# The way into a second attention, reordered: values before scores, half groups, turns, and a filler for TensorE

## What was changed

The second normalisation gets its own function: the first half's rows are normalised between the third and the fourth add, and ScalarE takes the second root after the high parts of the first half. `keep_busy` puts 20 matmuls whose result is not used before the first half's transposes and 6 after them. The values of batch 1 are projected before the first score. Logits are made in two groups of three matmuls in slots 0 and 2, keys are turned in halves in slots 4 and 8, the second memory product moves from slot 12 to 18, and the turning of the logits, now one of the turns, from slot 10 to 22, with VectorE's copy of them. The features of the keys of batch 1 are made by GpSimd ahead of low parts 4 and 5; ScalarE's share of the features is moved behind the logits and, for the last four, to slot 10.

```diff
+        def norm_vector_second(dve):
+            def add(r):
+                dve.wait_ge(s_out0, r + 1)
+                rows = X[:, 2 * r:2 * r + 2, :]
+                nc.vector.tensor_tensor(rows, bank[r][:, :].rearrange("p (t d) -> p t d", t=2), rows,
+                                        ALU.add).then_inc(s_out0_added, 1)
+                dve.wait_ge(s_out0_added, r + 1)
+                norm_stats(dve, 2 * r)
+                norm_stats(dve, 2 * r + 1)
+
+            add(0)
+            add(1)
+            norm_variance(dve, 1, 0)
+            add(2)
+            norm_rows(dve, 1, 0)
+            add(3)
+            norm_variance(dve, 1, 1)
+            norm_lo(dve, 1, 0)
+            norm_rows(dve, 1, 1)
...
             rotate(7)
+            feature(1)
             low_part(6)
             low_part(7)
-            feature(1)
+            feature(2)
+            feature(3)
             low_part(4)
             low_part(5)
-            feature(2)
-            feature(3)
...
+        def keep_busy(pe, count):
+
+            pe.wait_ge(s_l1_w, 3)
+            for n in range(count):
+                nc.tensor.matmul(bank[4][:, :], R1["w_hi"][:, 0, 0, 0:P], R1["w_hi"][:, 1, :, :].rearrange("p c d -> p (c d)"),
+                                 start=True, stop=True)
+
-        def l1_turn_keys(pe, b):
+        def l1_turn_keys(pe, b, r):
...
-            for tt in range(QT):
+            for tt in (2 * r, 2 * r + 1):
...
             project_values(1)
             project(3)
-            return project_values
+            project_values(2)
+            project_values(3)
...
             copy_values(3)
-            l1_lower(act, 2)
-            l1_lower(act, 3)
...
-        MIX_TURNS = {10: [("keyed", 0)], 12: [("keyed", 1)], 66: [("memory", 0), ("memory", 1)], 68: [("memory", 2), ("memory", 3)], 70: [("mixed", 0)],
+        MIX_TURNS = {10: [("keyed", 0)], 18: [("keyed", 1)], 22: [("logits", 0)], 66: [("memory", 0), ("memory", 1)], 68: [("memory", 2), ("memory", 3)], 70: [("mixed", 0)],
...
+            def front_work(pe, n, part):
+                if n in (0, 2):
+                    mix1_logits(pe, n // 2, part)
+                if n in (4, 8):
+                    l1_turn_keys(pe, n // 4 - 1, part)
+
             pe.wait_ge(s_values, QT)
             for n in range(0, SLOTS, 2):
                 t = n - LAG_T
                 if n == LAG_T - 1:
                     pe.wait_ge(s_k_rows, 4)
-                if n == LAG_T + 1:
-                    pe.wait_ge(s_lg, 1)
                 if 0 <= t < TILES:
                     turned(t)
                 if n < TILES:
                     score(2 * n)
                     score(2 * n + 1)
+                front_work(pe, n, 0)
...
-                if n == 10:
-                    l1_turn_keys(pe, 1)
-                    mix1_turn_logits(pe)
+                front_work(pe, n, 1)
...
-                if n in (0, 2):
-                    project_values(2 + n // 2)
-                if n in (4, 6):
-                    mix1_logits(pe, (n - 4) // 2)
-                if n == 8:
-                    l1_turn_keys(pe, 0)
...
                 if n == 0:
                     mix1_logits_turned_out(act)
                     nc.scalar.activation(L1a["gate"], L1a["gate"], ACT.Exp, scale=-1.0).then_inc(s_gates, 1)
-                    l1_lower(act, 4)
-                    l1_lower(act, 5)
+                    l1_lower(act, 2)
+                    l1_copy_keys(act, 0)
+                    l1_lower(act, 3)
                 if n == LAG_MAX + 1:
-                    l1_copy_keys(act, 0)
                     l1_copy_keys(act, 1)
-                    l1_lower(act, 6)
-                    l1_lower(act, 7)
+                    for i in range(4, CHUNKS):
+                        l1_lower(act, i)
...
                 if n == 11:
                     l1_mask_memory(dve, 0)
-                if n == 13:
+                if n == 19:
                     l1_mask_memory(dve, 1)
                     mix_gates(dve)
                     mix1_fill(dve)
+                if n == 23:
                     mix1_logits_out(dve)
...
             mix0_tensor(pe)
+            keep_busy(pe, 20)
             norm_tensor(pe, 1, 0)
-            project_values = l1_tensor_project(pe)
-            l1_attend_tensor(pe, project_values)
+            keep_busy(pe, 6)
+            l1_tensor_project(pe)
+            l1_attend_tensor(pe)
```

More of the change, by code:

```diff
@@ L128, in norm_lo, with norm_stats, norm_vector_first @@
                                         ALU.subtract).then_inc(s_xnl, 1)
-        def norm_vector(dve, n):
+        def norm_stats(dve, t):
+            nc.vector.bn_stats(stats[:, t, :], X[:, t, :]).then_inc(s_stats, 1)
+        def norm_vector_first(dve):
             for h in range(BATCH):
[L132 to L153, removed]
@@ L155, in norm_scalar @@
-        def norm_scalar(act, n):
-            for h in range(BATCH):
+                dve.wait_ge(s_x[h], 16)
+                for t in range(QT * h, QT * (h + 1)):
+                    norm_stats(dve, t)
+            norm_variance(dve, 0, 0)
+            norm_variance(dve, 0, 1)
+            norm_rows(dve, 0, 0)
+            norm_rows(dve, 0, 1)
+            norm_lo(dve, 0, 0)
+        def norm_vector_second(dve):
[16 more added lines that the diff above has]
+            norm_rows(dve, 1, 1)
@@ L157, in norm_scalar @@
+        def norm_scalar(act, n, halves=range(BATCH)):
+            for h in halves:
                 tiles = slice(QT * h, QT * (h + 1))
@@ L1046, in l1_turn_keys @@
                 pe.wait_ge(s_values, NT)
-            for tt in range(QT):
+            for tt in (2 * r, 2 * r + 1):
                 for m in range(KC):
-                    mm = nc.tensor.transpose(keys_bank[b][tt // 2][:, ((tt % 2) * KC + m) * P:((tt % 2) * KC + m + 1) * P],
+                    mm = nc.tensor.transpose(keys_bank[b][r][:, ((tt % 2) * KC + m) * P:((tt % 2) * KC + m + 1) * P],
                                              L1a["k_feat"][:, KC * b + m, tt * P:(tt + 1) * P], ident[:, :])
-                if tt % 2:
-                    mm.then_inc(s_kT, 1)
+            mm.then_inc(s_kT, 1)
         def l1_memory(pe, b):
@@ L1253, in turn_used @@
                 pe.wait_ge(s_att, j + 1)
+            elif old == "logits":
+                pe.wait_ge(s_lg, 1)
             elif old == "keyed":
@@ L1310, in l1_attend_loads, with l1_attend_tensor @@
                 max_load(sp, q)
-        def l1_attend_tensor(pe, project_values):
+        def l1_attend_tensor(pe):
             pairs, values, z, row_max, pT = R1["pairs"], L1a["values"], L1b["z"], L1b["row_max"], L1p["pT"]
@@ L1398, in l1_attend_tensor @@
                         l1_memory(pe, i)
+                    elif kind == "logits":
+                        mix1_turn_logits(pe)
                     elif kind == "memory":
@@ L1696, in mix1_pool, with mix1_logits @@
             chunk(FC - 1, last=True)
-        def mix1_logits(pe, x):
-            if x == 0:
+        def mix1_logits(pe, x, part):
+            if x == 0 and part == 0:
                 pe.wait_ge(s_m1_router, 3)
@@ L1702, in mix1_logits @@
             half = slice(x * SEQ, (x + 1) * SEQ)
[L1703 to L1709, removed]
+            terms = [(M1[ws][:, c, :], xs[:, c, half]) for ws, xs in
+                     (("router_hi", xnT_hi), ("router_lo", xnT_hi), ("router_hi", xnT_lo)) for c in range(KC)]
+            for k in range(3 * part, 3 * part + 3):
+                mm = nc.tensor.matmul(bank[5 + x][:, :], *terms[k], start=(k == 0), stop=(k == 5))
+            if part:
+                mm.then_inc(s_lgT_ps, 1)
         def mix1_logits_turned_out(act):
@@ L1718, in mix1_turn_logits @@
             pe.wait_ge(s_lgT, 2)
+            turn_free(pe, "logits", 0)
             for t in range(NT):
-                mm = nc.tensor.transpose(bank[7][:, t * E1:(t + 1) * E1], logits_turned[:, t * P:(t + 1) * P],
+                mm = nc.tensor.transpose(turn_bank("logits", 0)[:, t * E1:(t + 1) * E1], logits_turned[:, t * P:(t + 1) * P],
                                          ident[0:E1, 0:E1])
@@ L1847, in mix1_logits_out @@
             nc.vector.tensor_copy(L1d["logit"][:, :, 0:E1],
-                                  bank[7][:, 0:NT * E1].rearrange("p (t e) -> p t e", t=NT)).then_inc(s_lg, 1)
+                                  turn_bank("logits", 0)[:, 0:NT * E1].rearrange("p (t e) -> p t e", t=NT)).then_inc(s_lg, 1)
         def mix1_choose(dve):
@@ L1986, in _ @@
             mix0_scalar(act)
-            norm_scalar(act, 1)
+            norm_scalar(act, 1, halves=(0,))
             norm_hi(act, 1, 0)
+            norm_scalar(act, 1, halves=(1,))
             norm_hi(act, 1, 1)
@@ L1996, in _ @@
         def _(dve):
-            norm_vector(dve, 0)
+            norm_vector_first(dve)
             norm_lo(dve, 0, 1)
@@ L2021, in _ @@
             mix0_vector(dve)
-            norm_vector(dve, 1)
+            norm_vector_second(dve)
             l1_vector_project(dve)
```

## The program it belongs to

```python
x = L0_attn_x
xn = _layernorm(x, axis=-1)
x = x + _L0_attn_ref(xn, ...) + _L0_ffn_ref(xn, ...)      # causal attention; 16 experts
xn = _layernorm(x, axis=-1)
x = x + _L1_attn_ref(xn, ...) + _L1_ffn_ref(xn, ...)

def _L1_attn_ref(hidden_states, Wq, Wk, Wv, Wo, gate):    # 16 heads of 16
    q, k, v = (hidden_states @ w.T for w in (Wq, Wk, Wv))
    q = q * cos + rotate_half(q) * sin
    k = k * cos + rotate_half(k) * sin
    q, k, v = (split_heads(q), split_heads(k), split_heads(v))
    k_feat = jax.nn.elu(k) + 1.0
    memory = jnp.einsum('bhsd,bhse->bhde', k_feat, v)
    norm_term = k_feat.sum(axis=2)
    q_feat = jax.nn.elu(q) + 1.0
    mem_out = jnp.einsum('bhsd,bhde->bhse', q_feat, memory)
    mem_out = mem_out / jnp.einsum('bhsd,bhd->bhs', q_feat, norm_term)[..., None]
    scores = jnp.einsum('bhqd,bhkd->bhqk', q, k) * scale
    attn = jnp.einsum('bhqk,bhkd->bhqd', jax.nn.softmax(scores, axis=-1), v)
    g = jax.nn.sigmoid(gate)
    combined = g * mem_out + (1.0 - g) * attn
    return combined.transpose(0, 2, 1, 3).reshape(B, S, H) @ Wo.T

def _L1_ffn_ref(x, gate_w, ...):                          # 8 experts, top 2
    router_logits = x_flat @ gate_w.T
    ...
```

## The kernel as it stood

| | us |
|---|---|
| time, median of 3 | 731.74 (731.68 to 737.22) |
| the profiled execution | 733.25, span 731.2 |
| TensorE matmuls busy | 680.4 (93%) |
| VectorE busy | 462.2 (63%) |
| ScalarE busy | 377.8 (52%) |
| GpSimd busy | 336.9 (46%) |

### Profiler output for the unedited kernel

How to read it: one execution, slowest core, us unless ns; L and a number is a source line. 1 busy time by engine, 2 the same in 40 slices (tenths; PEclk the granted TensorE clock), 3 DMA queues, 4 the chain that set the end, 5 groups by cost and what they waited for, 6 DMA issues and landing times.

```text
span 731.2 us, 12558 instructions
## 1 busy us (share of the span) xinstructions
PE 680.4 (93%) x3762; PEld 525.0 (72%) x3762; DVE 462.2 (63%) x1143; ACT 377.8 (52%) x778; POOL 336.9 (46%) x410
## 2 busy tenths in 40 slices
PE   3989999999999999999999999688899998999996
PEld 2778888988888888888977666565344345877775
DVE  6566667575666767577465785776789875233333
ACT  2456556464655646466154664167577784222221
POOL 4666582265733565244132448095110000577773
PEclk9999999999999999999899999799999999999998
DMA  6100110010100300000015661033454103133321
GB/s 221 50 15 30 30 48 12 1 44 17 58 0 0 109 2 0 0 0 1 0 29 188 206 210 54 0 63 56 83 82 66 25 23 89 49 94 106 94 82 57
DMA packets 24100, 41.99 MB, mean 57 GB/s; under 512 B 5976, under 2 KB 12888, under 8 KB 24048
## 3 DMA queue, kind: packets, MB, share of 16 engines
q1 hardware_dynamic: 24048, 41.41, 20.4%
HBM read 33.89 MB, written 1.15 MB: 48 GB/s over the span
## 4 chain that ended last, share of the span: by engine, by line
PE 54%; issue 14%; DVE 12%; POOL 9%; ACT 7%; SPq 3%; DMA 2%; POOLq 1%; DVEq 0%; ACTq 0%
PE bank L332 9%; PE bank L684 4%; PE bank L1732 3%; PE bank L1356 3%; POOL rarena L1665 3%; DVE bank L406 3%; ACT rarena L384 3%; PE bank L1776 3%; PE bank L1336 2%; DVE farena L1460 2%; PE bank L294 2%; PE bank L263 2%; PE bank L676 2%; PE bank L677 2%; PE bank L280 2%
## 5 line engine op out<-in xcount | busy, mean ns | idle before, releaser
L499 POOL TENSOR_TENSOR farena<-farena,small 128x128 f32<-128x128 f32 (+3 forms) x128 | 91.6, 722 | 171.5 <-DVE small L427 169.1
L361 ACT ACTIVATE farena<-bank,small 128x128 f32<-128x128 f32 (+3 forms) x128 | 67.6, 528 | 108.6 <-DVE small L406 107.8
L1460 DVE TENSOR_REDUCE farena<-bank 128x1 f32<-128x512 f32 x128 | 80.3, 684 | 15.0 <-PE bank L1336 14.8
L332 PE MATMUL bank<-xnT_hi,rarena 128*128 128x512 f32 x256 | 84.0, 411 | 1.5 <-DVE xnT_lo L125 1.4
L1431 ACT ACTIVATE farena<-bank 128x1024 f32<-128x1024 f32 x64 | 63.1, 1022 | 26.0 <-PE bank L1324 25.8
L354 ACT ACTIVATE rarena<-bank 128x512 fp32r<-128x512 f32 (+3 forms) x128 | 55.7, 436 | 39.1 <-PE bank L294 38.7
L413 DVE TENSOR_TENSOR rarena<-bank,rarena 128x512 fp32r<-128x512 f32 (+3 forms) x128 | 62.2, 486 | 4.9 <-ACT rarena L354 4.3
L406 DVE CUSTOM_DVE_ANT_0 bank<-bank,mask 128x128 f32<-128x128 f32 (+3 forms) x128 | 62.9, 491 | 1.4 <-PE bank L310 0.6
L438 DVE SCALAR_TENSOR_TENSOR rarena<-bank,small,rarena 128x512 fp32r<-128x512 f32 x64 | 47.6, 745 | 22.6 <-ACT rarena L384 22.6
L1732 PE MATMUL bank<-xnT_hi,rarena 128*128 128x512 f32 x176 | 54.9, 403 | 3.0 <-DVE farena L1592 1.5
L1879 DVE TENSOR_TENSOR farena<-bank,farena 128x512 f32<-128x512 f32 x22 | 15.2, 692 | 66.8 <-PE bank L1732 66.8
(11 more groups left out here) (210 smaller groups left out, 1782.0 us busy)
## 6 DMA issues: line engine op xcount, KB each, us to landing
rarena<-routed SPq DMA_DIRECT2D x20, 512.0 KB, 4.2
rarena<-rarena SPq DMA_DIRECT2D x96, 64.0 KB, 2.3
farena<-in_m_chunk SPq DMA_DIRECT2D x33, 128.0 KB, 2.1
farena<-in_w_qk SPq DMA_DIRECT2D x16, 256.0 KB, 2.6
farena<-in_m_expert SPq DMA_DIRECT2D x16, 192.0 KB, 2.4
farena<-in_w_v SPq DMA_DIRECT2D x4, 512.0 KB, 3.2
farena<-in_w_o SPq DMA_DIRECT2D x4, 512.0 KB, 3.4
X<-in_x SPq DMA_DIRECT2D x2, 512.0 KB, 4.6
```

Source lines behind the costliest of these rows:

```text
L332: mm = nc.tensor.matmul(out, lhs, rhs, start=(m == 0), stop=(m == len(terms) - 1))
L361: nc.scalar.activation(prob[:, uu % 4, tri(i):tri(i) + w], score_bank[i % 2][:, 0:w], ACT.Exp, bias=neg_max[:, i:i + 1], scale=-1.0, accum ...
L499: nc.gpsimd.tensor_tensor(p, p, row_inv[:, uu % 2, i:i + 1].broadcast_to((P, (i + 1) * P)), ALU.mult).then_inc(s_prob, 1)
L1460: nc.vector.tensor_reduce(L1b["row_max"][:, q % 2, i, 2 * (n // QT % 2) + j:2 * (n // QT % 2) + j + 1], turn_bank("score", 2 * n + j), X_AXIS,
```

## A guess before measuring

No engine is full: a chain passes between VectorE, TensorE, ScalarE and GpSimd, with TensorE losing time to waits and low clock. 8 - 2.1 - 0.7 - 1 = 4 us, plus 1.5 us of clock, about 5.7 us: 726 us, range 721 to 731.

## Measured

The kernel now needs 1.2% less time.

The changed kernel was timed three times, each time beside the kernel before:

| set | changed, median us | before, median us | ratio, 95% interval |
|---|---|---|---|
| first | 725.11 (722.38 to 730.62) | 732.03 | 0.9883 [0.9845, 0.992] |
| second | 728.86 (723.16 to 729.98) | 733.93 | 0.991 [0.9872, 0.9948] |
| third | 725.99 (722.06 to 730.34) | 733.23 | 0.991 [0.9878, 0.9942] |

The account below looks back on a forecast made before the run.

Parts of the forecast that it names:

- The normalisation: start and clock: Before the first projection: start 1.3 us earlier, twelve matmuls in 3.2 instead of about 5 us; together some 3 us.
- The values ahead of the scores: Before the first score: batch 1's values (3.2 us) fill TensorE's wait for the pairs; scores start near 484.5, not 486.92.
- Half groups and slot 14: First score slots: half groups keep VectorE's maxima fed; slot 14 starts near 508 instead of 516.14, 8 us sooner.
- late first exponential: In the score slots: ScalarE's four lowerings in a row ahead of the first exponential take back about 1 us.
- less slow clock around slot 14: Score slots around slot 14: TensorE spends less time at the low clock, a gain of 1.5 us.

Follow-up runs that it names:

- front alone: The changed kernel with the old normalisation and without the 26 filler matmuls; 730.5 us, ratio 0.9956 [0.9934, 0.9979] to the kernel before.

## Afterwards

### Why the prediction was right, and which of its steps missed

**The main cause.** The change makes the kernel 5 to 7 us faster (ratio 0.991 [0.9878, 0.9942] in the last of three sets) because TensorE's work comes sooner in the first score slots. Counted from the end of layer 0, the slot of the second turned scores, slot 14, starts 9.4 us sooner (51.48 instead of 60.91 us): 3.3 us of it are there at the first score, from the new normalisation and its fillers, and 6.2 us are gained between the two, where the values of batch 1 no longer stand between the scores, other work is laid out in smaller pieces, and some is put off. Most of that is lost again to TensorE's clock and to the work put off: at the last turned scores 1.7 us were left in the slowest execution and 8.0 us in a faster one. Behind them every kernel with the new front gains 1.70 us more. The new front alone took 730.5 us and the new normalisation with its fillers alone 731.2 us, beside 733.6 us before; the ratios 0.9956 and 0.9977 multiply to 0.9933. What the clock costs is shown by six filler matmuls in slot 6, which do nothing else: they brought the front alone from 730.5 to 726.4 us and the whole change from 726.0 to 721.9 us. With the front alone the time at the lower level of the clock had grown from 27.8 to 40.8 us.

**The predicted time** of 726 us, 5.7 us below before, lies among the three medians of 725.1, 728.9 and 726.0 us. That it came so near is in part luck: a gain of 1.5 us from the clock was in truth a loss, the gain at slot 14 was larger than forecast, and a gain of 1.70 us behind the last turned scores had no term at all.

**The normalisation: start and clock.** Predicted was 1.3 us from an earlier start of the first projection, 2 us from its matmuls at full clock, 3 us together. From the end of layer 0 the projection starts 1.30 us earlier (10.63 instead of 11.93 us), and it takes 3.13 us until VectorE starts on its result, where it took 5.30 us; the granted clock of 460 to 470 us is 1.00 instead of 0.58. The first score comes 3.27 us earlier. So in the trace the step was right. In the kernel's time the whole of it was worth only about 2 us by itself, with an interval that reaches down to no gain (0.9977 [0.995, 1.0003]), and beside the front alone the new order without the fillers showed none.

**The values ahead of the scores.** Predicted was that they fill time in which TensorE waited for the pairs. With only this put back the kernel took 732.1 us against 728.9 us: TensorE waited 2.59 us for the DMA of the pairs again, and VectorE stood 3.00 us between the maxima of slots 0 and 2. The ratios' intervals overlap (0.9965 [0.9931, 1.0] and 0.991 [0.9872, 0.9948]), so the waits are shown and the size of 3.3 us is not settled.

**Half groups and slot 14.** The predicted 8 us sooner measured 9.4 us. Of it 3.8 us were to be lost again: 2.1 us for the second memory product and 0.7 us for the turning of the logits, which were put off to later slots and took 2.12 and 0.66 us there, and about 1 us for the late first exponential. Without filler in slot 6 that last wait isn't seen; with it, TensorE waited 0.68 to 1.44 us for the exponential in three traces. In the faster execution, where slot 14 came 9.9 us sooner, 1.9 us were lost by the last turned scores, less than the 3.8 us of the forecast.

**A term that was missing.** From the last turned scores to the first sixteen products of the output TensorE took 11.07 us before and 9.37 us with the new front. The turning of the logits now takes a turn in the three PSUM banks, so the turns behind it lie one bank further, and the mixture's first products wait 0.65 us instead of 1.48 and 0.63 us. The length is shown by every trace, that the shift of the turns is its cause is read from the code and the waits.

**The step that failed: 1.5 us "for less slow clock around slot 14".** The sign was wrong. The old front gave slots 0 to 8 a large piece each (values, logits, keys), and the clock was 1.00 from 495 to 515 us (0.83 in the 10 us before and after). The new front leaves slot 6 with four score matmuls in the time of VectorE's four maxima, about 2.6 us. In the profile the clock fell at 497.1 us, 3.6 us after that slot began, and was 0.60, 0.67 and 0.70 in the three stretches of 10 us from 495 us on. The memory products and turned scores then ran at the lower level. The time at that level grew by 13 us with the front alone. The stall on the late keys in slot 8, in which the clock fell there, isn't the cause by itself: in the faster execution the clock fell at 493.8 us, before that stall, and with filler in slot 6 the stall was 0.82 us long and the clock stayed up there. The fillers ahead of the projection may offset some of the slow time: it was 42.3 us for the change without them, and 22.4, 32.7 and 29.7 us in the three sets with them.

The Trainium skill, "TensorE: Matmul & The Clock Gate", section "A second HAM failure mode: psum-queue depth-cycling", tells of a kernel whose TensorE idles so shortly and often between groups of matmuls, while it cycles through PSUM banks, that the clock goes back and forth between its two levels. These traces agree as far as they go: from the start of slot 6 to the fall of the clock TensorE was busy for 2.22 of 2.62 us in the faster execution, with no wait longer than 0.2 us. No run tells the short gaps from the lighter work as a whole.

**What the spread is.** Two executions of the changed kernel had spans of 728.7 and 720.0 us. Of the 8.7 us, 2.3 us lie before the end of layer 0, which the change doesn't touch (clock 0.83 against 1.00 from 40 to 50 us). From there to the first score they ran alike (28.42 and 28.43 us); at the last turned scores they were 6.25 us apart, with a clock of 0.67 and 0.70 against 1.00 and 1.00 from 505 to 525 us and 0.83 against 1.00 from 550 to 560 us; behind that they ran alike again. The Trainium skill, same page, section "What's actually happening", says of the number of matmuls at the lower clock at the start of a kernel that "it's run-variable"; here the time at the lower level differed between executions in later stretches too, from 17.3 to 33.5 us in the third set.

**What stays open.** How much the 26 early fillers bring by themselves (2 to 4 us, intervals overlap), what time the stall of 1.08 us on the late keys in slot 8 costs (no run took it away), and how much half groups and turns bring apart from the values (they weren't tried alone).

### What to carry to other kernels

Where work is moved out of a slot to keep another engine fed, look at what is left in it: here a sparse slot cost TensorE its clock, and the slots behind it paid. A few filler matmuls in a gap are a cheap test of that: if the granted clock rises and the kernel gets faster, the clock was the cost. Read the moment of a fall from the granted clock in short stretches, not from matmuls that take longer: they may be waiting. Where buffers are handed round in turns, adding a user shifts all later ones, and so what they wait for. Put independent work ahead of a first consumer that waits for a transfer anyway: here 3.0 us of it delayed the first score by 0.2 us.

### What the runs showed of the hardware that was not expected

In the faster execution the clock fell after 5 us in which TensorE counted as busy for 4.26 us and no wait was longer than 0.34 us (488.77 to 493.77 us); busy time in the profile is no sign that the clock will hold. Six matmuls of 128x512, 1.95 us by the trace, took 4.1 us off the time of two kernels. And over the 18 executions of the changed kernel, the time goes with the time at the lower level: by a straight line through them, an estimate, each us at that level costs 0.35 us.
